# Block transposes of queries and keys written in order, with the strided access moved to their readers

## The chip, the cores and the metric

The kernel runs on one core of one Trainium2 chip. The metric is device time in microseconds (us); lower is better. The core has five engines that work side by side and meet through semaphores: TensorE (PE in the profile; PEld is its loading of the stationary operand), VectorE (DVE), ScalarE (ACT), GpSimd (POOL), and SyncE (SP), which here only issues DMAs. A name with a q behind it (ACTq, POOLq) is the engine's instruction queue.

## The reference

Tokens are 2 x 4096 rows x of 512. Each is normalised (layernorm), goes through an attention block and through a mixture-of-experts block, and the result is x + attention * silu(experts):

```python
qkv = einsum('bsm,mhd->bshd', xn, Wqkv) + bqkv     # 16 heads of 96
q, k, v = split(qkv, 3, axis=-1)                   # (b, s, 16, 32) each
for i in range(0, seq_len, 64):                    # seq_len = q.shape[-2]
    scores = einsum('...hqd,...hkd->...hqk', q[i:i+64], k[:i+64]) / sqrt(d)
    w = softmax(where(causal mask, scores, -1e9))
    out[i:i+64] = einsum('...hqk,...hvd->...hqd', w, v[:i+64])
y = einsum('bshd,hdm->bsm', out, Wout) + bout
...
top_logits, top_idx = top_k(xn @ w_gate, 2)        # 8 experts
inter = silu(h0) * h1                              # by expert, 512 to 256
out = sum over the 2 experts of weight * (inter @ wo)
```

In this layout `q.shape[-2]` is the axis of the 16 heads. So the attention runs within each token, over its 16 heads, with a causal mask by head number: head h sees the heads up to h.

## The kernel before

**Stages.** `prepare` (to about 34 us) builds constants and splits the weights of queries and keys into two 16-bit parts. `attend_and_route` (to about 860 us) makes the attention's weights and chooses experts. `experts` works through 136 tiles of gathered rows. `combine` mixes the experts' results with the attention's output.

**The attention loop.** It runs over 64 tiles of 128 tokens, as 8 turns (u) of 8 steps (s), with one more turn to finish. Each engine has its own instruction order, written out by hand in a `body(u)`; a step works on several tiles at once, each some steps behind the newest. For the newest tile i:

- SyncE loads 128 token rows (`xs`); VectorE (`bn_stats`, L600 to L603) and GpSimd (`rstd`, a power, L460) find the spread, VectorE normalises (L613), SyncE stores the rows.
- One step later TensorE turns the tile by matmuls with the identity (L751), ScalarE takes the high 16-bit part (`xT_hi`, L486), VectorE the low one (`xT_lo`, L618).
- One more step later TensorE computes keys, then queries (L126 bias, L723 to L725) into two PSUM banks of 128 tokens x 512, where a column is head * 32 + dimension, and the narrow side products (value sums and expert logits).
- In the same step VectorE turns both (L631): `v.transpose` turns each block of 32 x 32 on its own. Partition 32g + n, column 32h + d becomes partition 32g + d (token group g, dimension d), with one column for each (token n of the group, head h). **The order of these 512 columns is (t h)**: token outer, head inner, so that the 16 heads of a token stand together and two tokens fill 32 columns, a "block" (BLOCKS = 16). The transpose produces 32 tokens of a head at a time, so its writes step by 16 elements, 64 bytes.
- ScalarE spreads the keys (L498): four ACTIVATEs, one for each token group g of 32 partitions, copy `k_turned` into `k_diag[block, g, 32]`, which is zero elsewhere.
- Two steps later TensorE adds the mask (L759) and, for each of 16 blocks, multiplies the block's 32 columns of `q_turned` (the stationary operand) with the 128 columns of `k_diag` of that block (L763). Four blocks go to the four 32-partition strips of one PSUM bank. Each of these matmuls on 32-bit numbers appears as two records, each with a load.
- VectorE takes the maximum and subtracts it (L608, L610), ScalarE takes the exponential (L491), VectorE sums (L623).

A score row belongs to one token and head, and the 32 columns to two tokens' heads; `mask` leaves a token's own earlier heads and puts a large negative number elsewhere. Once a turn VectorE sums weights for 8 tiles (L566 to L574; `same_token` tells which of the two tokens a row has), and `combine` reorders the rows with a permutation matrix `turn_rows` (L1071 to L1074, four GpSimd copies).

**Once a turn besides.** VectorE chooses the two experts of 8 tiles (steps 1 and 2), sums the weights (step 3) and finds the tokens' places (step 4, L580 to L592). GpSimd scatters token numbers with 16 indirect DMAs (`scatter`, L452) in steps 5, 6 and 7. ScalarE issues the load of one expert's `wi` (1 MB, L513) at step 5, after its wait for `k_turned`; VectorE takes its maximum at step 6 (L650) and waits for the load in its place in the order. GpSimd reduces that over partitions (L464) at step 7, before the last scatters and before the next turn's first `rstd`.

**Order.** The engines' queues are in order: an instruction that waits holds up all behind it on its engine. The waits that matter here: L631 waits for TensorE's keys or queries and for the readers of the buffer (`k_turned` is single, `q_turned` double); TensorE's transposes of xs wait for L613, the scores for `k_diag_ready` and `qt_ready`; L618 waits for ScalarE's L486.

**Preparation.** GpSimd builds `mask` for each of four partition groups by an `affine_select` over 32 x 512 (L218) and one over 32 x 256 (L222), then reduces the maxima of the weights over partitions (L229). VectorE meanwhile builds `same_token` (L251), splits the biases (L257 to L261) and takes the maximum of wq (L265).

## Time and profile before

| | |
|---|---|
| median of 3 runs | 1787.06 us (1783.92 to 1794.67) |
| span of the profiled execution | 1787.2 us |
| PE busy | 1453.6 us (81%) |
| DVE busy | 1056.0 us (59%) |
| ACT busy | 667.7 us (37%) |
| POOL busy | 545.0 us (30%) |

The busy shares are averages over stages with different limits. The page cuts the span into 40 slices of 44.7 us; a digit is the busy share in tenths, PEclk the granted TensorE clock in tenths of full speed:

```profile
PE   0998494948668695950599999999999998999998
DVE  5675483938456575865244444444444444899999
ACT  1443252524233342530244444444444443444443
POOL 2103131221313131314121212121212211888886
PEclk9999696988789796985799999999999999999999
```

The first 18 slices are preparation and attention loop: no engine is busy throughout, and the digits of PE swing between 9 and 4 with the turns. The slices from the 20th are the expert stage, where PE is busy all the time, and the last six are `combine`. How to read the rows further down: a "releaser" is the instruction whose semaphore ended a wait; "issue" is time in which the profile shows nothing that the engine waited for; the number behind a line's op is start and duration in us, and x4 is a count.

### The profile page before, as it was taken

What the parts mean: (1) busy time and instruction counts of PE and PEld (TensorE: products, weight loads), DVE (VectorE), ACT (ScalarE), POOL (GpSimd) and SP (SyncE); (2) the same over time, 40 slices, a digit from 0 to 9 for tenths busy, and PEclk for the clock granted to TensorE, in tenths of its full rate; (3) what the DMA queues carried; (4) which work ended last, traced back from release to release, by engine and by line L of the source; (5) the groups of instructions that cost most, each with busy time, mean ns of one, the idle gap of its engine ahead of it and who ended that gap; (6) DMA issues with size and microseconds to landing.
All of it is one profiled execution on the core that took longest, in us unless ns stands there. A gap on an engine that the chain in (4) does not pass through costs nothing. (4 is left out here: it accounts for less than half of the span.)

```text
span 1787.2 us, 32027 instructions
## 1 busy us (share of the span) xinstructions
PE 1453.6 (81%) x9221; PEld 887.5 (50%) x9285; DVE 1056.0 (59%) x2000; ACT 667.7 (37%) x1141; POOL 545.0 (30%) x568
## 2 busy tenths in 40 slices
PE   0998494948668695950599999999999998999998
PEld 0444252524334352530366666666666664777666
DVE  5675483938456575865244444444444444899999
ACT  1443252524233342530244444444444443444443
POOL 2103131221313131314121212121212211888886
PEclk9999696988789796985799999999999999999999
DMA  2324132232313242410244343434344343688886
GB/s 99 100 66 66 36 84 34 73 50 70 60 47 65 53 76 36 92 20 0 80 115 112 112 116 107 117 106 117 108 115 109 114 114 104 219 259 256 259 260 228
DMA packets 115022, 190.05 MB, mean 106 GB/s; under 512 B 35280, under 2 KB 43472, under 8 KB 114992
## 3 DMA queue, kind: packets, MB, share of 16 engines
q1 hardware_dynamic: 79152, 107.80, 21.0%
q0 software_dynamic: 25216, 69.30, 15.0%
q10 hardware_dynamic: 10624, 12.58, 3.0%
q8 instruction: 15, 0.25, 0.1%
q14 instruction: 15, 0.12, 0.0%
HBM read 120.08 MB, written 69.53 MB: 106 GB/s over the span
## 5 line engine op out<-in xcount | busy, mean ns | idle before, releaser
L861 POOL DMA_INDIRECT xg<-xn_rows_scratch,rows x136 | 128.5, 945 | 525.5 <-PE psum L966 471.2
L498 ACT ACTIVATE k_diag<-k_turned,qk_inv 32x512 f32<-32x512 f32 x256 | 184.0, 719 | 236.7 <-DVE k_turned L631 234.3
L751 PE MATMUL psum<-ident,xs 128*128 128x128 f32 x256 | 48.3, 320 | 224.2 <-DVE xs L613 224.2
L949 PE MATMUL psum<-wi_hi,xgT_hi 128*128 x544 | 206.9, 380 | 0.3 <-DVE xgT_lo L912 0.3
L950 PE MATMUL psum<-wi_lo,xgT_hi 128*128 x544 | 206.8, 380 | 0.0
L951 PE MATMUL psum<-wi_hi,xgT_lo 128*128 x544 | 206.7, 380 | 0.0
L923 DVE SCALAR_TENSOR_TENSOR gated<-th,psum 128x256 f32<-128x256 f32 x136 | 57.3, 422 | 227.5 <-ACT th L894 227.5
L460 POOL TENSOR_TENSOR rstd<-rstd,minus_half 128x1 f32<-128x1 f32 x64 | 35.8, 560 | 479.9 <-DVE rstd L603 412.2
L912 DVE TENSOR_TENSOR xgT_lo<-psum,xgT_hi 128x512 f16<-128x512 f32 x136 | 94.1, 692 | 125.1 <-ACT xgT_hi L877 125.1
L877 ACT ACTIVATE xgT_hi<-psum 128x512 f16<-128x512 f32 x136 | 81.2, 597 | 183.4 <-PE psum L966 183.4
L751 PEld LDWEIGHTS psum<-ident,xs 128*128 128x128 f32 x256 | 31.6, 160 | 225.7 <-DVE xs L613 134.5
L452 POOL DMA_INDIRECT lists_scratch<-number,place x128 | 128.0, 1000 | 50.1 <-issue 41.1
L966 PE MATMUL psum<-ident,xg 128*128 128x128 f32 x544 | 84.1, 278 | 67.5 <-DMA xg<-xn_rows_scratch,rows 67.3
L991 PE MATMUL psum<-wo_hi,iT_hi 128*128 x272 | 132.4, 487 | 1.1 <-ACT iT_hi L883 1.1
L894 ACT ACTIVATE th<-psum,half_inv 128x256 f32<-128x256 f32 x136 | 64.5, 474 | 155.5 <-PE psum L951 155.5
L491 ACT ACTIVATE weight<-weight 128x512 f32<-128x512 f32 x64 | 40.3, 630 | 212.1 <-DVE weight L610 211.8
L966 PEld LDWEIGHTS psum<-ident,xg 128*128 128x128 f32 x544 | 65.8, 141 | 94.5 <-DMA xg<-xn_rows_scratch,rows 68.4
L1219 PE MATMUL psum<-wout_hi,hT_hi 128*128 128x512 f32 x256 | 108.7, 424 | 0.0
L995 PE MATMUL psum<-wo_hi,iT_lo 128*128 x272 | 107.2, 394 | 0.0
L993 PE MATMUL psum<-wo_lo,iT_hi 128*128 x272 | 107.2, 394 | 0.0
L126 PE MATMUL psum<-biases,ones_r 2*128 2x512 f32 x192 | 97.8, 509 | 11.2 <-DVE hT_lo L1165 5.0
L613 DVE TENSOR_SCALAR xs<-xs,mv,rstd 128x512 f32<-128x512 f32 x64 | 45.1, 705 | 103.5 <-POOL rstd L460 103.5
(214 smaller groups left out, 3449.3 us busy)
## 6 DMA issues: line engine op xcount, KB each, us to landing
expert_rows_scratch<-e_out SPq DMA_DIRECT2D x136, 256.0 KB, 3.2
xs<-in_x_rows SPq DMA_DIRECT2D x64, 256.0 KB, 3.1
xn_rows_scratch<-xs SPq DMA_DIRECT2D x64, 256.0 KB, 2.0
xr<-in_x_rows SPq DMA_DIRECT2D x64, 256.0 KB, 4.2
out<-final SPq DMA_DIRECT2D x64, 256.0 KB, 2.5
raw<-in_wi ACTq DMA_DIRECT2D x16, 512.0 KB
raw<-in_wo ACTq DMA_DIRECT2D x8, 512.0 KB, 3.5
rows<-lists_scratch SPq DMA_DIRECT2D x136, 0.5 KB, 2.0
```

The lines of the kernel that those rows point to most:

```text
L126: tensor.matmul(bank[:], sb["ones_r"][rows], sb["biases"][rows], start=True, stop=False)
L452: pool.indirect_dma_start(dram["lists"], IndirectOffsetOnAxis(place[:, k, j:j + 1], 0), number[:, j:j + 1], None).then_inc(scattered, 16)
L498: last = a.activation(k_diag[s % 2][part, :, group, :], k_turned[part, :].rearrange("p (b c) -> p b c", c=GROUP), ACT.Copy, scale=sb["qk_i ...
L861: pool.indirect_dma_start(xg[s][:], None, dram["xn_rows"], IndirectOffsetOnAxis(rows[s][:, 0:1], 0)).then_inc(gathered[s], 16)
L949: m.matmul(banks[2 + o][:], xT_hi[o][:, k, :], weights("wi_hi", e, k), start=k == 0, stop=False)
L950: m.matmul(banks[2 + o][:], xT_hi[o][:, k, :], weights("wi_lo", e, k), start=False, stop=False)
L951: last = m.matmul(banks[2 + o][:], xT_lo[o][:, k, :], weights("wi_hi", e, k), start=False, stop=k == KD - 1)
L966: last = m.transpose(banks[s][:, P * k:P * k + P], xg[s][:, P * k:P * k + P], sb["ident"][:])
L991: m.matmul(banks[6 + s][:], iT_hi[s][:, k, :], weights("wo_hi", e_down, k), start=k == 0, stop=False)
L993: m.matmul(banks[6 + s][:], iT_hi[s][:, k, :], weights("wo_lo", e_down, k), start=False, stop=False)
L995: last = m.matmul(banks[6 + s][:], iT_lo[s][:, k, :], weights("wo_hi", e_down, k), start=False, stop=k == KF - 1)
L1219: m.matmul(out[:], hT_hi[b][:, c, :], w_hi[:, c, :], start=False, stop=False)
```

## The change

Both transposes now write their columns in the order that they are produced, **(h t)**: head outer, token inner. Block b then holds tokens b and b + 16 of a group, and its 32 columns lie 16 elements (64 bytes) apart: `by_token` is the view that reads them, used by ScalarE's four spreading copies and by the score matmuls for the stationary operand. `k_diag` is written as before, and the products have the same shapes; within a block the 32 columns are now in the order (head, token) where they were (token, head). What depends on that order follows: the mask, `same_token`, the halves of `sumsT` that are added, and `turn_rows`.

```diff
@@ prepare, GpSimd
-                g.iota(second[:], pattern=[[0, BLOCKS], [HEADS, 2]], base=0, channel_multiplier=0,
+                g.iota(second[:], pattern=[[0, BLOCKS], [1, 2]], base=0, channel_multiplier=0,
...
-                    pool.wait_ge(consts, n + 1)
-                    first = part[:, :, 0:HEADS]
-                    g.affine_select(out=first, in_=first, compare_op=ALU.is_ge, fill=MASKED, base=HEADS - 1,
-                                    pattern=[[0, BLOCKS], [0, HEADS]], channel_multiplier=-1).then_inc(consts, 1)
-                    n += 2
+                    n += 1
@@ prepare, VectorE
-                st.did(v.tensor_scalar(rowno[:, 1:2], rowno[:, 1:2], HEADS, None, ALU.bitwise_and)); st.wait()
+                st.did(v.tensor_scalar(rowno[:, 1:2], rowno[:, 1:2], 1, None, ALU.bitwise_and)); st.wait()
...
+                st.did(v.tensor_scalar(second[:], sb["same_token"][:], 1.0, -MASKED, ALU.subtract, ALU.mult)); st.wait()
+
+                dve.wait_ge(consts, ZEROED + 3 + GROUPS)
+                by_head = sb["mask"][:].rearrange("p b (h t) -> p (b h) t", t=2)
+                st.did(v.tensor_tensor(by_head, by_head, second[:, 0:1, :].to_broadcast([P, BLOCKS * HEADS, 2]), ALU.add))
@@ attend_and_route
-        sumsT = halves[:, 1].rearrange("p i (t h) -> p i t h", t=2)
+        sumsT = halves[:, 1].rearrange("p i (h t) -> p i h t", t=2)
...
+        def by_token(turned):
+
+            return turned.rearrange("p (c b) -> p b c", b=BLOCKS)
@@ ScalarE, L498
-                                                    k_turned[part, :].rearrange("p (b c) -> p b c", c=GROUP), ACT.Copy,
+                                                    by_token(k_turned[part, :]), ACT.Copy,
@@ VectorE, L574 and L631
-                                           sumsT[:, :, 0, :], sumsT[:, :, 1, :], ALU.add))
+                                           sumsT[:, :, :, 0], sumsT[:, :, :, 1], ALU.add))
...
-                                v.transpose(turned_to.rearrange("p (t h) -> p h t", h=HEADS),
-                                            bank[:].rearrange("p (h d) -> p h d", h=HEADS)).then_inc(ready, 1)
+                                v.transpose(turned_to, bank[:]).then_inc(ready, 1)
@@ TensorE, L763
-                                last = m.matmul(BANK_S[strip, P * c:P * c + P], q_turned[s % 2][:, GROUP * b:GROUP * b + GROUP],
+                                last = m.matmul(BANK_S[strip, P * c:P * c + P], by_token(q_turned[s % 2][:])[:, b],
@@ combine, GpSimd
-                to = turn_rows[:].rearrange("p (g c j t) -> p g c j t", g=GROUPS, c=GROUPS, t=2)
+                to = turn_rows[:].rearrange("p (g t c j) -> p g c j t", g=GROUPS, c=GROUPS, t=2)
```

In the loops no instruction is added, removed or moved; only in the preparation does the order change. GpSimd's order there, as the difference between before and after (mask is the score mask, p_mx and p_mxa the maxima of the weights before and after their reduction over partitions; "ISA" is an instruction without a name):

```order
-L218 AFFINE_SELECT mask<-mask 32x512
-L222 AFFINE_SELECT mask<-mask 32x16x16
-L218 AFFINE_SELECT mask<-mask 32x512
-L222 AFFINE_SELECT mask<-mask 32x16x16
-L229 ISA
-L229 ISA p_mxa<-p_mx 128x1 x2
-L229 ISA p_mxa<-p_mx 128x2
+L218 AFFINE_SELECT mask<-mask 32x512 x4
+L225 ISA
+L225 ISA p_mxa<-p_mx 128x1 x2
+L225 ISA p_mxa<-p_mx 128x2
 L169 UNCONDITIONAL_BRANCH
```

(The piece begins at the third of the four partition groups; the first two read the same.) The four operations over 32x16x16 are gone, and the four over 32x512 stand in a row ahead of the reductions. VectorE's order at the end of the small constants, before the change, with the semaphores that an instruction waits for (bias_in is the DMA of the biases; wi_hi is used as room for the raw weights and biases):

```order
L250 CAST rowf<-rowno 128x1
L251 TENSOR_SCALAR same_token<-second,rowf 128x32 [waits prep_dve_step]
L257 TENSOR_REDUCE bv_sum<-wi_hi 128x32 [waits bias_in]
L258 CAST biases<-wi_hi 96x512
L259 TENSOR_TENSOR wi_hi<-wi_hi,biases 96x512 [waits prep_dve_step]
L260 TENSOR_SCALAR wi_hi<-wi_hi,rowf 96x512 [waits prep_dve_step]
```

And the same place after it:

```order
L246 CAST rowf<-rowno 128x1
L247 TENSOR_SCALAR same_token<-second,rowf 128x32 [waits prep_dve_step]
L248 TENSOR_SCALAR second<-same_token 128x32 [waits prep_dve_step]
L252 TENSOR_TENSOR mask<-mask,second 128x512 [waits consts,prep_dve_step]
L258 TENSOR_REDUCE bv_sum<-wi_hi 128x32 [waits bias_in]
L259 CAST biases<-wi_hi 96x512
L260 TENSOR_TENSOR wi_hi<-wi_hi,biases 96x512 [waits prep_dve_step]
```

Two operations stand ahead of the biases now, and the second waits for GpSimd's mask (consts).

## Rows read from the trace of the kernel before

**Rows 1.** Waits, 100 to 800 us: waiter and releaser; total us, times, longest us.
```profile
DVE e_mx L650 <- DMA raw<-in_wi: 109.0, 7, 22.4
...
DVE xs L613 <- POOL rstd L460: 93.6, 14, 14.0
...
DVE q_turned L631 <- PE psum L725: 6.4, 10, 1.7
```

**Rows 2.** Timeline of TensorE: start us, us, engine, line, op, tiles, count.
```profile
407.56 1.12 PE L751 MATMUL psum<-ident,xs 128*128 128x128 f32 x4 [11.79 <-DVE xs L613]
...
435.09 0.64 PE L751 MATMUL psum<-ident,xs 128*128 128x128 f32 x4
...
443.33 0.63 PE L751 MATMUL psum<-ident,xs 128*128 128x128 f32 x4
```

**Rows 3.** Timeline of VectorE, turn 4.
```profile
434.58 1.07 DVE L631 STREAM_TRANSPOSE q_turned<-psum 128x512 f32<-128x512 f32 x1 [0.43 <-PE psum L725]
...
443.01 0.67 DVE L623 TENSOR_REDUCE total<-weight 128x16 f32<-128x512 f32 x1
443.60 1.03 DVE L631 STREAM_TRANSPOSE k_turned<-psum 128x512 f32<-128x512 f32 x1
444.49 1.01 DVE L631 STREAM_TRANSPOSE q_turned<-psum 128x512 f32<-128x512 f32 x1
...
480.07 2.29 DVE L650 TENSOR_REDUCE e_mx<-raw 128x1 f32<-128x2048 f32 x1 [18.09 <-DMA raw<-in_wi]
```

**Rows 4.** Timelines of ScalarE (first row) and GpSimd, turn 4.
```profile
452.68 0.41 ACTq L513 DMA_DIRECT2D raw<-in_wi  x1
...
450.21 1.21 POOL L452 DMA_INDIRECT lists_scratch<-number,place  x1 [0.87 <-POOL number L446]
...
491.78 0.38 POOL L464 PARTITION_ALL_REDUCE e_mxa<-e_mx  x1 [7.64 <-issue]
```

**Rows 5.** By line: operation and count; duration ns min/median/max, first and last start.
```profile
L631 DVE STREAM_TRANSPOSE k_turned<-psum x64: 1026/1035/1047, 55.4 to 792.5; 128x512 f32<-128x512 f32 x64
...
L608 DVE TENSOR_REDUCE top<-psum x64: 674/681/692, 67.5 to 801.0; 128x16 f32<-128x512 f32 x64
...
L572 DVE STREAM_TRANSPOSE weight<-weight x8: 445/445/445, 139.8 to 807.1; 128x256 f32<-128x256 f32 x8
...
L498 ACT ACTIVATE k_diag<-k_turned,qk_inv x256: 715/720/725, 56.4 to 795.7; 32x512 f32<-32x512 f32 x128
```

**Rows 6.** Groups by line, 100 to 800 us: busy us, mean ns; idle before.
```profile
L491 ACT ACTIVATE weight<-weight 128x512 f32<-128x512 f32 x59 | 37.2, 630 | 198.1 <-DVE weight L610 197.8
...
L486 ACT ACTIVATE xT_hi<-psum 128x512 f16<-128x512 f32 x57 | 33.7, 592 | 1.0
```

**Rows 7.** TensorE: loads of L763, a window (PE, PEld, clock), timeline.
```profile
L763 PEld LDWEIGHTS psum<-k_diag,q_turned x72: 105/110/111, 419.0 to 435.9; 128*32 128x32 f32 x72
...
427.22:427.26 0.04, 0.03 (x4) 0.03 (x5) 1.00 0.00 0
...
426.35 0.10 PEld L723 LDWEIGHTS psum<-side_hi,xT_hi 128*128 128x128 f16 x1
426.38 0.10 PEld L724 LDWEIGHTS psum<-side_lo,xT_hi 128*128 128x128 f16 x1
...
427.23 1.08 PE L763 MATMUL psum<-k_diag,q_turned 128*32 128x128 f32 x32
```

**Rows 8.** Timeline of GpSimd, last turn.
```profile
810.53 1.20 POOL L452 DMA_INDIRECT lists_scratch<-number,place  x1 [3.84 <-DVE place L590]
```

**Rows 9.** Timelines of GpSimd (two rows) and VectorE, preparation.
```profile
10.06 0.51 POOL L222 TENSOR_SCALAR_AFFINE_SELECT mask<-mask 32x256 bf16<-32x256 bf16 x1
...
17.08 0.38 POOL L229 PARTITION_ALL_REDUCE p_mxa<-p_mx  x1 [6.51 <-issue]
...
6.62 1.01 DVE L257 TENSOR_REDUCE bv_sum<-wi_hi 128x32 f32<-128x512 f32 x1 [2.61 <-DMA wi_hi<-in_biases]
...
11.10 2.29 DVE L265 TENSOR_REDUCE p_mx<-wi_hi 128x1 f32<-128x2048 f32 x1
```

More of the change, by code:

```diff
@@ L250, in _ @@
                 st.did(v.tensor_copy(rowf[:, 2:3], rowno[:, 1:2])); st.wait()
-                st.did(v.tensor_scalar(sb["same_token"][:], second[:], rowf[:, 2:3], None, ALU.is_equal))
+                st.did(v.tensor_scalar(sb["same_token"][:], second[:], rowf[:, 2:3], None, ALU.is_equal)); st.wait()
+                st.did(v.tensor_scalar(second[:], sb["same_token"][:], 1.0, -MASKED, ALU.subtract, ALU.mult)); st.wait()
+                dve.wait_ge(consts, ZEROED + 3 + GROUPS)
+                by_head = sb["mask"][:].rearrange("p b (h t) -> p (b h) t", t=2)
+                st.did(v.tensor_tensor(by_head, by_head, second[:, 0:1, :].to_broadcast([P, BLOCKS * HEADS, 2]), ALU.add))
                 dve.wait_ge(bias_in, 64)
@@ L571, in sum_weights @@
                                            sb["same_token"][:].unsqueeze(1).to_broadcast(many), ALU.mult)); st.wait()
-                    st.did(v.transpose(sumsT.rearrange("p i t h -> p (i t h)"),
+                    st.did(v.transpose(sumsT.rearrange("p i h t -> p (i h t)"),
                                        sums.rearrange("p i b t -> p (i b t)"))); st.wait()
                     st.did(v.tensor_tensor(sb["weight_sum"][:, bass.ds(T * u, T), :],
-                                           sumsT[:, :, 0, :], sumsT[:, :, 1, :], ALU.add))
+                                           sumsT[:, :, :, 0], sumsT[:, :, :, 1], ALU.add))
                 def place_tokens(u):
```

## The prediction, made before the changed kernel ran

> **What bounds the kernel now.** I read the busy shares and the granted clock of the page first, then the waits of the attention loop (about 46 to 800 us, 64 tiles of 128 tokens in 8 turns of 8), then one turn in the timeline of each engine. The change touches this loop, the preparation ahead of it, and a few small copies at the start of the last stage. The expert stage and the last stage, from about 860 us on, keep every instruction of their loops, so I move nothing there.
>
> In the loop's waits [rows 1] two entries are long. VectorE waits 109.0 us in 7 turns for the DMA that loads the experts' wi matrix, and 93.6 us for rstd from GpSimd. Against that it waits only 6.4 us for TensorE at the query transpose. The timeline of turn 4 (counted from 0) shows why. TensorE starts a tile at 435.09 and the next at 443.33 [rows 2]: 8.24 us per tile without a gap. VectorE, with its routing work, falls a little behind it: the query transpose of one step waits for TensorE (434.58, 0.43 us idle), that of the next starts at 444.49, 1.2 us after TensorE had the queries [rows 3]. Then ScalarE issues the load of wi at 452.68, GpSimd starts the scatters at 450.21 [rows 4], and VectorE stands still until 480.07 [rows 3]. After that GpSimd needs 7.64 us in which the profile shows no releaser before its all-reduce at 491.78 [rows 4], and more before the next rstd; that is the 93.6 us. So a turn has three pieces: 45 us in which TensorE sets the pace (407.56 [rows 2] to 452.68), a DMA wait of some 27 us, and a GpSimd chain for the rest.
>
> **What the change gives VectorE.** A block transpose of 128x512 now takes 1035 ns, while another VectorE operation that reads 512 columns from PSUM takes 681 ns, and the one transpose that already writes in order (128x256) takes 445 ns [rows 5]. VectorE's slope is (2290 - 681) / (2048 - 512) = 1.05 ns per column, from the maximum over 2048 columns at 480.07 [rows 3]; 445 plus 256 more columns would be 713 ns. So it is the stride and not the transposing that costs: (1035 - 681) / 512 = 0.69 ns per column. With the writes in order I expect about 700 ns. On the engine the next instruction starts 0.89 us after the key transpose (443.60 to 444.49) [rows 3]; with the 0.59 that an ordinary operation of that size takes (443.01 to 443.60) each transpose gives 0.30 us, 128 of them 38 us of VectorE time. The Trainium skill (Vector Engine (DVE) Microarchitecture Reference, measured rates, the SBUF access granule) has 1.054 ns per column for runs and 1.71 when the destination hops at every element; the trace, with its difference of 0.69, agrees with it.
>
> Most of the 38 us is not on the path. Where TensorE sets the pace a faster VectorE only waits longer for it. On the path are these:
> - From the query transpose at 434.58, which waits for TensorE and so does not move, VectorE runs without waiting for TensorE until wi is issued. The tokens' places are ready three transposes later (query, key, query), so the scatters start 0.9 us earlier; the key transpose that releases the issue of wi ends four transposes later, 1.2 us earlier. The landing of wi depends on both. I take 1.05 us per turn, 7 turns: **-7.4**.
> - Turn 0 has no such DMA wait, but its maximum of wi follows a query transpose: **-0.3**.
> - In the tail of the loop, up to the last scatters at 810.53 that wait for VectorE's place [rows 8], two steps with two transposes each are VectorE's own chain: **-1.2**.
>
> The bounds of a transpose: at least 0 saved (if reading PSUM in 32-blocks were the cost), at most 0.35.
>
> **What the change asks of ScalarE.** The four spreading copies per tile read k_turned with a step of 64 bytes, 256 copies in all. One takes 720 ns now [rows 5]. No row shows a strided read on this engine. Lower bound: no change. Upper bound: the whole time of a strided VectorE pass on top, 720 + 1035 = 1755 ns. Nearest is the extra that VectorE pays for the same step: 720 + 354 = 1074 ns, so the four take 4.3 us instead of 2.9. What hides it is TensorE's 8.24 us. The chain that could show it is the loop key transpose, copies, xT_hi, exponential, sum, next key transpose: X + 0.59 + 0.63 [rows 6] + 0.59 (the sum, 443.01 to 443.60) + 0.69 (the transpose in order) + some 0.06 of hand-over = X + 2.56. It passes 8.24 at X = 5.7 us, 1.42 us per copy. Behind the copies on ScalarE stand xT_hi (VectorE's xT_lo waits for it) and the issue of wi, which waits for k_turned and not for the copies to end. In the steps just ahead of wi, where VectorE is late, the room is about a microsecond less. At 4.3 it costs **0**. The Trainium skill (the same page and section) also has 2.50 ns per column on VectorE for a step of 24 words; if that held here, a copy would be an estimated 1.5 us, just over the threshold, and no run here shows it yet.
>
> **What it asks of TensorE.** The score matmuls take q_turned as the stationary operand, 32 columns with the step of 64 bytes. The 32 loads of a tile each take 105 to 111 ns at the full clock, and in the 40 ns from 427.22 four matmuls and five loads are under way [rows 7]: the four strips load side by side. A group of 32 lasts 1.08 us, so a round of four is (1.08 - 0.27) / 7 = 0.116 us. A load's record is mostly latency: 128-column loads of 95 to 98 ns follow one another every 25 ns [rows 7]. A strided load adds 32 x 0.69 = 22 ns to an occupancy well below the round, and hides; only the first of a group is exposed. Lower bound 0. Upper bound: one read after another, 4 x 32 x (1.05 + 0.69) = 223 ns per round. I take 0.05 us per group. It counts where TensorE sets the pace: four steps in each of seven turns and seven in turn 0, 35 in all: **+1.8**.
>
> **Preparation.** GpSimd loses four affine_selects, each 0.50 us plus a hand-over: the mask is ready at 7.8 us instead of 10.57 [rows 9]. VectorE gets a 128x32 and a 128x512 operation and now waits for GpSimd's mask, with the biases and the first maximum of wq queued behind it. 7.85 + 0.65 = 8.5 instead of 6.62, so 1.9 us later, and the maximum is done at 15.3 instead of 13.4. The all-reduce starts at 17.08 after 6.5 us of "issue" following the last affine_select [rows 9]; those would now end at 14.3, so the maximum releases it at 15.4: **-1.7** (between 0 and -2.6). The other edits (a stride of 2 in eight additions, four 128x32 copies in the last stage) cost under 0.5 us together and are taken as 0.
>
> **Sum.** The profiled execution spans 1787.2 us, which is also the median of the three runs (1787.06). 1787.2 - 7.4 - 0.3 - 1.2 + 1.8 - 1.7 = 1778.4.
>
> **Rivals.**
> - *The lead is lost in the DMA wait.* In seven turns it sums to 109.0 us, the longest 22.4 [rows 1], against an average of 15.6; it changes by more than the 1.05 us that I expect to move it. If wi lands when other transfers let it, only preparation and tail stay: 1787.2 - 3.2 + 1.8 = about 1786. Chance 0.16.
> - *Serial weight loads, slower.* If the strips share one read stream, a round takes 0.223 instead of 0.116 us, 8 rounds 0.86 us more per group, 35 groups +30 us where the forecast has +1.8: 1778 + 28 = 1806. It decides from 29 ns per load on, a quarter of the round. Against it: by VectorE's slope even the loads in order would then take 4 x 32 x 1.05 = 134 ns, more than the round that the rows show, and none of the loads under way together is longer than 111 ns. The Trainium skill (Advanced Engine Details and Errata, Memory Cachelines) says that accesses that each meet another 16-byte line are penalised, without a number for weights; that speaks for some cost on both readers. Chance 0.09.
> - *ScalarE becomes the bound, slower.* From 1.42 us per copy the loop is longer than TensorE's step. At 1.6 us, between that and the upper bound, it is 8.96 us, 0.72 more in 35 steps (+25), and the lead of 7.4 is gone: 1778 + 32 = 1810. That a strided pass would have to cost ScalarE more than twice what it costs VectorE (0.70 us on top of a copy against 0.35) speaks against it. Chance 0.09.
> - *More of the 38 us is on the path.* If VectorE set the pace in more steps than I read, 0.3 us x 2 in all 64 steps: down to 1787 - 40 = 1747. The 6.4 us of waits for TensorE at only 10 places [rows 1] leave it some room, but TensorE's gapless 8.24 us speaks against it. Chance 0.07.
>
> The forecast has 0.59. **Range.** 1764 to 1800 takes in the forecast, the lost lead and the lower ends of the slow cases. About 1% is what a measurement of this kernel can tell from no change. Faster by over 1% (below 1769): 0.07 plus a good draw of the DMA waits, 0.14. Slower (above 1805): most of the two slow rivals, 0.14. Within: 0.72.
>
> **What would show it.** Transposes at 690 to 710 ns; copies at 1.0 to 1.2 us with xT_lo not waiting for ScalarE; the score group at 1.1 us; TensorE's step still 8.24 to 8.3; from the first to the last issue of the paced stretch (tile start 407.56 to wi at 452.68 now) about 1.2 us less; all-reduce at 15.4. Copies above 1.4 us or a group above 1.5 us would prove the forecast wrong, as would VectorE's waits for TensorE not growing.

## The result, and the profile after

The changed kernel takes 1740.7 us, the median of 4 runs (1733.0 to 1751.33), beside 1786.72 us for the kernel before in the same session (4 runs): ratio 0.974, interval 0.970 to 0.979. The forecast was 1778.4 us with a range of 1764 to 1800, so the time lies 23 us below the range, and the gain of 46 us is five times the 8.8 us forecast.

The page of the changed kernel: span and busy times.

```profile
span 1741.1 us, 32022 instructions
...
PE 1450.8 (83%) x9221; PEld 889.5 (51%) x9285; DVE 1021.8 (59%) x2002; ACT 783.9 (45%) x1141; POOL 543.1 (31%) x564
```

VectorE lost 34 us of work (1056.0 before) and ScalarE gained 116 (667.7 before). The saved time lies in the attention loop alone: its last spreading copies start at 749.2 us where they started at 795.7, that is 46.5 us of the 46.1 by which the span shrank.

The operations themselves came out close to the sizes forecast. Changed kernel, by line: count, duration ns min/median/max, first and last start.

```profile
L636 DVE STREAM_TRANSPOSE k_turned<-psum x64: 699/705/718, 55.3 to 744.9; 128x512 f32<-128x512 f32 x64
L636 DVE STREAM_TRANSPOSE q_turned<-psum x64: 666/716/719, 58.4 to 745.5; 128x512 f32<-128x512 f32 x64
```

```profile
L503 ACT ACTIVATE k_diag<-k_turned,qk_inv x256: 1141/1163/1337, 56.1 to 749.2; 32x512 f32<-32x512 f32 x128
```

```profile
L767 PEld LDWEIGHTS psum<-k_diag,q_turned x2048: 131/139/178, 66.3 to 752.3; 128*32 128x32 f32 x187
```

Against [rows 5] a transpose is 330 ns shorter and a copy 443 ns longer; against [rows 7] a load is 29 ns longer. What the loop waits for has changed far more. Waits of the changed kernel from 100 to 800 us: waiter and releaser; total us, times, longest.

```profile
DVE xs L618 <- POOL rstd L465: 67.0, 13, 13.4
...
DVE e_mx L654 <- DMA raw<-in_wi: 56.0, 6, 12.1
...
DVE stats L605 <- DMA xs<-in_x_rows: 33.5, 6, 10.8
...
DVE q_turned L636 <- PE psum L729: 15.6, 21, 1.4
...
DVE e_mx L654 <- issue: 10.6, 1, 10.6
```

The last row is the wait for wi of turn 7: the profile names no releaser there, but ahead of this instruction the program waits for wi alone. So the seven waits for wi fell from 109.0 to 66.6 us, and the wait for rstd from 93.6 to 67.0 [rows 1]; a new one, for the token rows, is 33.5 us (1.5 before). The three together fell from 204.1 to 167.1, by 37 us: most of the gain, in waits on instructions that the change does not touch. Turn 4 shows how. Timelines of the changed kernel, TensorE's tile starts, then VectorE, ScalarE's queue, SyncE's queue and GpSimd: start, duration, engine, line, operation, count.

```profile
408.68 0.64 PE L755 MATMUL psum<-ident,xs 128*128 128x128 f32 x4
416.96 0.64 PE L755 MATMUL psum<-ident,xs 128*128 128x128 f32 x4
```

```profile
442.00 2.29 DVE L654 TENSOR_REDUCE e_mx<-raw 128x1 f32<-128x2048 f32 x1 [7.81 <-DMA raw<-in_wi]
```

```profile
425.21 0.94 ACTq L518 DMA_DIRECT2D raw<-in_wi  x2
```

```profile
426.05 0.34 SPq L425 DMA_DIRECT2D xs<-in_x_rows  x1
```

```profile
422.99 1.21 POOL L457 DMA_INDIRECT lists_scratch<-number,place  x1 [0.87 <-POOL number L451]
...
453.02 0.38 POOL L469 PARTITION_ALL_REDUCE e_mxa<-e_mx  x1 [6.95 <-issue]
```

TensorE has 8.28 us per tile (8.24 before). From the issue of wi to its maximum it is now 16.8 us; in [rows 3, 4] it was 27.4. Over turns 1 to 7 that piece sums to 130.4 us (18.5, 16.7, 19.8, 16.8, 21.1, 17.9, 19.6) where it was 174.4 (32.0, 24.6, 26.3, 27.4, 22.7, 19.1, 22.3): 44 us of the 46. The paced piece in front of it (to wi's issue) fell by 13 us, the piece behind it rose by 9. In that last piece GpSimd's all-reduce comes 13 us later after the maximum than before, summed over the seven turns, so from wi's issue to the all-reduce the gain is 31 us (36.2 us per turn on average before, 31.8 after).

In the paced piece the forecast lead is to be seen. Windows of turn 4, the kernel before and the changed one: the first step and the rest, up to wi's issue. Columns: window and its length, busy us (instructions) of PE, PEld, DVE, ACT and POOL, granted clock, DMA share, GB/s.

```profile
407.56:418.19 10.63, 10.27 (x74) 5.40 (x76) 10.02 (x15) 4.55 (x7) 0.55 (x1) 0.76 0.20 74
418.19:452.68 34.49, 33.77 (x335) 18.08 (x340) 31.93 (x73) 17.06 (x26) 6.83 (x8) 1.00 0.24 76
```

```profile
381.94:391.73 9.79, 9.43 (x74) 5.16 (x76) 9.19 (x15) 6.35 (x7) 0.56 (x1) 0.83 0.34 88
391.73:425.21 33.48, 32.90 (x319) 17.50 (x319) 29.68 (x73) 24.43 (x26) 6.59 (x8) 1.00 0.25 78
```

The rest, at the full clock in both, is 1.01 us shorter: the lead. The first step comes after TensorE stood idle for 11.79 and 10.68 us; its granted clock is 0.76 and 0.83, so part of it runs at 1.2 GHz, and it is 0.84 us shorter. Over seven turns the first steps give 5.5 of the 13 us, and the clock can account for no more than that in this piece.

One row of the kernel before, SyncE's timeline, was not read for the prediction:

```profile
452.63 0.34 SPq L420 DMA_DIRECT2D xs<-in_x_rows  x1
```

There the load of a tile's token rows goes out 0.05 us ahead of wi, at 452.68 [rows 4]. It is released by TensorE; wi's issue is released by VectorE's key transpose. Making VectorE earlier put wi 0.84 us **ahead** of the token load. The DMA queues show what that does in the 3.6 us after wi's issue. Columns: packets that start in the window, MB, and the time that these packets take, in whole, as a share of the window on 16 engines (so it can pass 100%); q10 is ScalarE's queue (wi), q1 SyncE's (tokens), q0 GpSimd's (the lists). Kernel before, 452.70 to 456.30:

```profile
q1 hardware_dynamic: 11, 0.02, 62.6%
q0 software_dynamic: 32, 0.00, 0.7%
```

Changed kernel, 425.22 to 428.82:

```profile
q10 hardware_dynamic: 405, 0.41, 74.8%
```

Before, no packet of wi starts in these 3.6 us, and eleven of the token load take 0.626 x 16 x 3.6 = 36 us. The first eight of them take all but 0.2 us of that, 1.12 x 16 x 2 / 8 = 4.5 us each. Kernel before, 452.70 to 454.70, then from 453.90 to 456.19, when no packet of any queue starts:

```profile
q1 hardware_dynamic: 8, 0.02, 112.0%
```

```profile
DMA packets 0, 0.00 MB, mean 0 GB/s; under 512 B 0, under 2 KB 0, under 8 KB 0
```

After, 405 packets of wi start in the 3.6 us and none of the token load. Turn 4 is typical: in turns 2 to 7 wi's first packet starts 3.6 to 4.3 us after its issue in the kernel before, and 1.1 us after it in the changed one. Turn 1 is the exception. There wi already went 0.08 us ahead before the change, its first packet started after 1.1 us, and yet the maximum came 32.0 us after the issue, the longest of all. Being first does not by itself make every turn short.

The packets are not the whole wait either. In turn 4 of the kernel before the last packet of wi starts at 471.9, and the maximum follows at 480.07. The queues in between, 472.10 to 480.00:

```profile
q1 hardware_dynamic: 23, 0.03, 4.3%
q0 software_dynamic: 80, 0.00, 1.3%
```

On average of turns 1 to 7 wi's last packet starts 14.4 us after the issue before and 11.9 us after the change, and the maximum comes 10.6 and 6.7 us behind that. So about 2.5 of the 6.3 us per turn lie in the packets and the rest behind the last one.

### The profile page after: what moved, and what is told of

Its sections match the earlier page's. It is cut to its first block and busy times, and to the rows that moved or that the text cites. A ratio compares the mean times of both kernels' runs of the same rounds, so it can differ in the third digit from the quotient of the medians.

```text
span 1741.1 us, 32022 instructions
## 1 busy us (share of the span) xinstructions
PE 1450.8 (83%) x9221; PEld 889.5 (51%) x9285; DVE 1021.8 (59%) x2002; ACT 783.9 (45%) x1141; POOL 543.1 (31%) x564
## 5 line engine op out<-in xcount | busy, mean ns | idle before, releaser
L503 ACT ACTIVATE k_diag<-k_turned,qk_inv 32x512 f32<-32x512 f32 x256 | 300.1, 1172 | 174.0 <-DVE k_turned L636 171.6
L1112 ACT ACTIVATE hT_hi<-psum 128x512 fp32r<-128x512 f32 x64 | 38.3, 598 | 152.6 <-PE psum L1211 152.6
L1225 PE MATMUL psum<-wout_hi,hT_lo 128*128 128x512 f32 x256 | 102.1, 399 | 0.0
```

Source lines behind the costliest of these rows:

```text
L503: last = a.activation(k_diag[s % 2][part, :, group, :], by_token(k_turned[part, :]), ACT.Copy, scale=sb["qk_inv"][part])
L1225: last = m.matmul(out[:], hT_lo[b][:, c, :], w_hi[:, c, :], start=False, stop=c == HC - 1)
```

## The experiments

Ratios are against the kernel before on the same chip in the same session (its median was 1768.55 us for both runs of part 1 and the first of parts 2 and 3, 1771.55 for the second of parts 2 and 3 and for part 4, 1788.58 for part 5 and the first of part 6, and 1803.77 for the last), so ratios are compared and not times. **Theory D** says that the order on the DMA engines is the cause: while the lists' transfers are running, wi's load is fast when it goes ahead of the token load and slow when it is behind. **Theory F** says that two loads issued at the same moment hinder each other, whatever their order. **Theory G** says that the lists' transfers cost the same wherever they lie. The other theories are told in the expectations themselves. "To the maximum" is the time from wi's issue to VectorE's maximum, mean of turns 1 to 7 (24.9 us before, 18.6 after). It spreads widely from turn to turn, and each figure is from one execution; the four kernels with the lists in their place in which wi isn't clearly ahead of the token load have 22.0 to 24.9 us.

**1. The two halves of the change.** Only the writes:

```diff
-                                v.transpose(turned_to.rearrange("p (t h) -> p h t", h=HEADS),
-                                            bank[:].rearrange("p (h d) -> p h d", h=HEADS)).then_inc(ready, 1)
+                                v.transpose(turned_to, bank[:]).then_inc(ready, 1)
```

> The kernel before with the transposes writing in order and nothing else changed: the readers stay as they were and so read columns in the wrong order, the mask too, so the scores are not the reference's; all instructions and sizes are those of before. Theory A (the gain comes through VectorE: the issue of wi moves 1.2 us ahead, past the load of xs on SyncE, which TensorE paces, and the DMA wait shrinks by 6 us per turn): the transposes take 0.70 us, wi is issued at least 0.5 us before the xs load that it now shares its moment with, issue of wi to its maximum falls from 24.9 to about 18.5 us on average, and the time is 1741 +- 10 us. Theory B (the strided readers, by their SBUF accesses or by ScalarE's other timing, change the DMA wait): issue to maximum stays near 25 us and the time is 1787 - 12 = 1775 us or more.

Measured 1725.72 us, ratio 0.976 (0.969 to 0.983), 15.3 us to the maximum. (The readers are left as they were, so that each token's heads are mixed in another order.) Only the readers:

```diff
-                                                    k_turned[part, :].rearrange("p (b c) -> p b c", c=GROUP), ACT.Copy,
+                                                    by_token(k_turned[part, :]), ACT.Copy,
...
-                                last = m.matmul(BANK_S[strip, P * c:P * c + P], q_turned[s % 2][:, GROUP * b:GROUP * b + GROUP],
+                                last = m.matmul(BANK_S[strip, P * c:P * c + P], by_token(q_turned[s % 2][:])[:, b],
```

> The kernel before with the two strided readers and nothing else changed: the transposes write with the stride as before, so the readers take wrong columns and the scores are not the reference's. Theory A: copies at 1.16 us and loads at 139 ns as in the changed kernel, no gain: wi is issued at the same moment as the xs load, its wait stays near 25 us, the time is 1787 to 1795 us. Theory B: the wait falls to about 18.5 us and the time to about 1750 us.

Measured 1771.87 us, ratio 0.999 (0.995 to 1.003), 22.0 us to the maximum. The writes bring all of it, and the strided readers, 116 us more of ScalarE's time, cost nothing that can be measured.

**2. The order alone, with no faster transpose.** In the kernel before, the token load of step 7 is held back by a later semaphore, first by 3.6 us:

```diff
-                            after(sp, turned, i - XBUFS + 1)
+                            after(sp, hi_ready if s == 7 else turned, i - XBUFS + 1)
```

> The kernel before, results unchanged, with one wait of SyncE moved: the load of xs for step 7 waits for hi_ready in place of turned, so it goes out some 3.5 us after wi and no longer together with it. Theory A (the order of the two issues decides the wait for wi): issue to maximum falls from 24.9 to 17 to 19 us, the time to 1745 +- 10 us with VectorE's transposes as slow as before. Theory C (it is not the order against the xs load but wi's distance to the scatters, 2.2 us instead of 2.5, or the earlier moment itself): no change, 1787 +- 6 us, issue to maximum near 25 us.

Measured 1774.48 us, ratio 1.002 (0.999 to 1.005). To the maximum it fell to 16.2 us, as theory A (D by another name) wants, but its 1745 us was missed: the tokens themselves now came late. GpSimd's all-reduce stands in its order behind the rstd of just these tokens, so it needs both loads: from wi's issue it came after 35.1 us, where the kernel before has 36.2. Waits of this kernel, 100 to 800 us:

```profile
DVE stats L600 <- DMA xs<-in_x_rows: 56.0, 8, 11.3
DVE e_mx L650 <- DMA raw<-in_wi: 47.6, 7, 14.8
```

Then by about 1 us:

```diff
-                            after(sp, turned, i - XBUFS + 1)
+                            if s == 7:
+                                sp.wait_ge(scores_done, T * u + 3)
+                            else:
+                                after(sp, turned, i - XBUFS + 1)
```

> The kernel before, results unchanged, with one wait of SyncE changed: the load of xs for step 7 waits for scores_done of TensorE's next matmul group in place of turned, about 1.1 us later, so that it follows the issue of wi by about 1 us as it does in the changed kernel, with VectorE as slow as before. Theory D (what matters is that the issue of wi comes clearly before that of xs, but the xs load not so late that it is itself held up, as it was at 3.6 us): wi's issue to its maximum plus that to the all-reduce falls from 36.2 us per turn on average to about 31, the time by 7 x 5 = 35 us, ratio 0.98. Theory E (it is wi's moment against the scatters, 2.2 us behind the first one and not 2.5, or the earlier places of the tokens): no change, ratio 1.00.

Measured 1745.61 us, ratio 0.985 (0.977 to 0.992): 26 us gained by making one 256 KB load of each turn **later**, with no instruction faster. ScalarE's and SyncE's queues, turn 4, then the DMA queues from 439.38 to 442.98, then the waits:

```profile
439.36 0.94 ACTq L516 DMA_DIRECT2D raw<-in_wi  x2
```

```profile
440.33 0.34 SPq L423 DMA_DIRECT2D xs<-in_x_rows  x1
```

```profile
q10 hardware_dynamic: 416, 0.42, 63.4%
```

```profile
DVE stats L603 <- DMA xs<-in_x_rows: 53.5, 10, 10.1
DVE e_mx L653 <- DMA raw<-in_wi: 38.6, 7, 16.2
```

The packets of wi move at once, as in the changed kernel: 14.9 us to the maximum, and 31.5 to the all-reduce, near the 31 that theory D had. Wi is still issued 2.47 us behind the first list DMA, as in the kernel before, so its distance to the lists (theories C and E) isn't what gained.

**3. The change without the order.** In the changed kernel, wi's issue waits for the same semaphore as the token load, about 0.9 us more; nothing else changes:

```diff
                             after(act, wo_lo_ready, u)
+                            act.wait_ge(turned, T * u + 6)
```

> The changed kernel, results unchanged, with the issue of wi held until TensorE has turned the tile that also releases the xs load, so that the two go out together again, as before the change (0.9 us later than in the changed kernel). Theory A: issue to maximum goes back from 18.6 to about 25 us in seven turns, the time to 1741 + 7 x 7 = 1785 us. Theory C: only the 0.9 us per turn are lost, 1741 + 6 = 1747 us, with issue to maximum at 18 to 19 us.

Measured 1768.42 us, ratio 0.999 (0.996 to 1.002): the whole gain is gone, for 0.9 us per turn, with 22.8 us to the maximum and 34.9 to the all-reduce. Queues and VectorE, turn 4, and the DMA queues from 442.98 to 446.58:

```profile
442.96 0.43 ACTq L519 DMA_DIRECT2D raw<-in_wi  x1
```

```profile
442.98 0.34 SPq L425 DMA_DIRECT2D xs<-in_x_rows  x1
```

```profile
467.85 2.29 DVE L655 TENSOR_REDUCE e_mx<-raw 128x1 f32<-128x2048 f32 x1 [16.74 <-DMA raw<-in_wi]
```

```profile
q1 hardware_dynamic: 35, 0.07, 53.7%
```

Again no packet of wi (q10) in 3.6 us. To tell the order from the coincidence, wi was put clearly behind the token load, 1.3 us in turn 4 (444.87 and 443.55):

```diff
+                            act.wait_ge(scores_done, T * u + 3)
                             for k in range(2):
```

> The changed kernel, results unchanged, with the issue of wi held until TensorE's next score group, about 1.9 us later than in the changed kernel, so that the load of xs goes out first by about 1 us. Theory D: the packets of wi stand behind those of xs and of more scatters, issue to maximum about 24 us, the time that of the kernel before or some us more, ratio 0.995 to 1.01. Theory F (only the coincidence of the two issues is bad, either order apart from it is good): ratio 0.98.

Measured 1772.16 us, ratio 1.001 (0.998 to 1.005), with 22.2 us to the maximum and a wait for wi of 107.9 us. Apart is no better than together: theory F falls. What counts is that wi is first, as long as the tokens aren't much later for it (part 2).

**4. Without the lists.** The 16 indirect DMAs a turn and the waits for them are left out of both kernels (the experts then read lists that nobody wrote):

```diff
-                    for j in range(part * 3, min(T, part * 3 + 3)):
-                        for k in range(2):
-                            pool.indirect_dma_start(dram["lists"], IndirectOffsetOnAxis(place[:, k, j:j + 1], 0),
-                                                    number[:, j:j + 1], None).then_inc(scattered, 16)
```

> The kernel before with the 128 indirect DMAs that write the token lists left out, and the waits for them; the lists keep zeros, so every expert row is token 0 and the result is not the reference's. Everything that GpSimd issues in steps 5 to 7 but rstd and the all-reduce is gone. All theories that blame the transfers: wi's issue to its maximum falls from 24.9 to about 11 us as in turn 0, where there are no scatters, and about 14 us per turn go, plus some 17 us of the tail's scatters and their landing: ratio about 0.92. Against it would stand a wait that stays above 18 us.

> The same omission in the changed kernel: the result is not the reference's. Theory D: without scatters the order of wi and xs is worth little, so the change gains only VectorE's lead of 1 us per turn, its tail and nothing else: 8 to 15 us less than the kernel before without scatters. If instead the change is worth 40 us here too, the gain has nothing to do with the scatters.

Measured 1576.60 us (0.891, 0.883 to 0.898) for the kernel before and 1574.57 us (0.889, 0.882 to 0.896) for the changed one: a difference of 2 us, less than the spread of the runs (1575 to 1581 and 1569 to 1577), where theory D expected 8 to 15. To the maximum it is 7.9 and 8.7 us, and VectorE has no wait for wi left in either. By line, the spreading copies of the two, first and last start at the end:

```profile
L490 ACT ACTIVATE k_diag<-k_turned,qk_inv x256: 715/720/724, 56.1 to 611.7; 32x512 f32<-32x512 f32 x128
```

```profile
L495 ACT ACTIVATE k_diag<-k_turned,qk_inv x256: 1142/1163/1327, 55.0 to 604.6; 32x512 f32<-32x512 f32 x128
```

In the profiled executions the loop ends 7.1 us earlier, near the prediction's -7.4; the medians of the whole can't confirm it. 184 of the 195 us that the lists cost the kernel before lie ahead of the last spreading copies. In the kernel before without lists, wi and a token load still go out together (437.04 and 436.99), and it costs nothing. DMA queues from 437.00 to 440.60:

```profile
q10 hardware_dynamic: 490, 0.50, 39.1%
q1 hardware_dynamic: 144, 0.26, 23.9%
```

Here 144 token packets take 0.239 x 57.6 us = 13.8 us, 0.10 us each, where the first eight took 4.5 us with the lists under way. So neither load is slow by itself, nor are the two together.

**5. The lists elsewhere.** Both kernels, 4 of the list DMAs at step 7 and 6 each at steps 0 and 1 of the next turn:

```diff
+                        if s < 2 and in_range(u - 2, NB):
+                            scatter(u - 2, False, range(2 + 3 * s, 5 + 3 * s))
...
-                        if s >= 5 and in_range(u - 1, NB):
-                            scatter(u - 1, s - 5)
+                        if s == 7 and in_range(u - 1, NB) and not (isinstance(u, int) and u == NB):
+                            scatter(u - 1, True, range(2))
```

> The changed kernel with the order of GpSimd's 16 list transfers of a turn changed: before the weight load's wait there are none of them; 4 are issued after the second all-reduce, at step 7, 6 each at steps 0 and 1 of the next turn (in the last turn all 16 at step 5, as before). Nothing is left out. The theory that the weight load (wi) is slow because its packets share the rings with the lists' 4-byte packets (theory D, with the order on the rings as what the change won) expects wi's issue to VectorE's maximum at 9 to 13 us where the changed kernel has 18.5, so 5 to 7 us off each of 7 turns, 35 to 50 us: 1690 to 1710 us, ratio 0.95 to 0.96 against the kernel before. If the lists' transfers cost the same wherever they lie (theory G: it is their GpSimd work and the traffic itself, paid on the path in any place), the time stays within 1% of the changed kernel, 1725 to 1760 us, ratio 0.975 to 0.99, and the output projection's weights, loaded at step 1, or the wait for the lists at step 4 show the waits instead.

> The same move of the lists' transfers on the kernel before: 4 at step 7, 6 each at steps 0 and 1 of the next turn. Nothing is left out. Theory D expects wi's issue to maximum to fall from 25 us to 9 to 14 us and the change to be worth little once the lists' packets are away from the weight load: within 10 us of the changed kernel with the same move, both near 1700 us, ratio about 0.96. Theory G expects the gap between the two to stay at 30 to 45 us (ratio of this one about 1.00 to the kernel before, the other's 0.975).

Measured 1788.67 us (0.999, 0.996 to 1.002) and 1788.48 us (1.001, 0.998 to 1.004). Both theories missed in part. As theory D wants, wi is fast (9.6 us to the maximum in the changed kernel, 8.0 in the other, and no wait for wi stands among VectorE's any more) and the change is worth nothing once the lists are away from wi. But 1700 us was wrong: as theory G wants, the wait comes back, now for the tokens, and larger than its 1725 to 1760 us had it. The gap of 30 to 45 us between the two kernels, which G expected to stay, is gone. Waits of the changed and of the old kernel with the lists moved:

```profile
DVE stats L609 <- DMA xs<-in_x_rows: 91.8, 7, 17.1
```

```profile
DVE stats L604 <- DMA xs<-in_x_rows: 92.9, 7, 18.1
```

**6. How much lead.** The changed kernel with the token load another 1 us later, by the same edit as in 2:

> The changed kernel with the token load that SyncE issues at step 7 held back until the scores of the third tile of this turn are done, about 1 us more, so about 1.9 us behind wi's issue instead of 0.9 us. Theory D in its form 'being ahead of the token load is all there is' expects no further gain: 1735 to 1748 us, ratio 0.972 to 0.98, as the changed kernel. The form 'each us of lead is worth more' expects a further 1 to 3 us a turn: 1715 to 1735 us. If the token load's own lateness counts (in the run with the load 3.6 us behind wi the second pass waited for it), the time rises towards 1755 us.

Measured 1748.85 us, ratio 0.980 (0.973 to 0.987), with the token load 2.15 us behind wi in most turns where it was 0.85. The wait for wi fell on to 37.9 us (from 66.6) and that for the tokens rose to 70.8: no further gain, and the interval overlaps that of the changed kernel.

Last, the changed kernel with the lists started behind wi's issue instead of 2.2 us ahead of it, and dealt out as 4, 6 and 6 (the 2 us that were meant came out as 4.1 in turn 4):

```diff
-                    for j in range(part * 3, min(T, part * 3 + 3)):
+                    for j in range(max(0, part * 3 - 1), part * 3 + 2):
...
+                        if s == 5 and not (isinstance(u, int) and u in (0, NB)):
+                            pool.wait_ge(scores_done, T * u + 3)
```

> The changed kernel with GpSimd's list transfers of a turn started about 4 us later, about 2 us behind the weight load's (wi's) issue instead of 2.2 us ahead of it (GpSimd waits at step 5 until the scores of the third tile of the turn are done), and dealt out as 4, 6 and 6 over steps 5, 6 and 7 where it was 6, 6 and 4. Nothing is left out. The theory that the time is set by what is already on the rings when wi's packets arrive expects wi's issue to VectorE's maximum to fall from 18.5 us to 10 to 13 us, and the all-reduce to follow it by 4 to 6 us; of that some is given back in the token load of step 7, which now meets the lists' packets. Net 0 to 6 us off a turn: 1700 to 1745 us, ratio 0.95 to 0.975. The theory that the lists' transfers cost the same wherever they lie expects the gain in the maximum to come back in waits for the token load and for rstd: 1740 to 1790 us, ratio 0.975 to 1.00, as when they were moved to steps 7, 0 and 1.

Measured 1744.48 us beside 1803.77 us for the kernel before, ratio 0.970 (0.966 to 0.973); the changed kernel has 0.974 (0.970 to 0.979) on another chip. It is the lowest ratio of all, but the intervals overlap, so whether it beats the changed kernel stays open. To the maximum it is 12.4 us and to the all-reduce 25.6. The first theory of the expectation had both the maximum and the ratio; the second, that the lists cost the same anywhere, had 0.975 to 1.00 and is missed. Turn 4, the queue of ScalarE, the first list DMA and VectorE's maximum; then the waits:

```profile
419.61 0.94 ACTq L520 DMA_DIRECT2D raw<-in_wi  x2
```

```profile
423.70 1.20 POOL L457 DMA_INDIRECT lists_scratch<-number,place  x1 [0.87 <-POOL number L451]
```

```profile
432.28 2.24 DVE L656 TENSOR_REDUCE e_mx<-raw 128x1 f32<-128x2048 f32 x1
```

```profile
DVE stats L607 <- DMA xs<-in_x_rows: 71.7, 10, 18.8
...
DVE xs L620 <- POOL rstd L465: 53.3, 15, 5.7
...
DVE stats L607 <- issue: 23.2, 2, 12.8
```

The wait for wi is gone, and of its 66.6 us some 38 came back as waiting for tokens; with the last row, two waits at the same place for which the profile names no releaser, it is 61.

## Why the prediction was wrong, point by point

- **Transposes, 700 ns:** right (705 and 716). So was the reading that the stride costs, not the transposing: (1035 - 705) / 512 = 0.64 ns per column. The Trainium skill (Vector Engine (DVE) Microarchitecture Reference, measured rates, the SBUF access granule) has 1.71 ns per column for a destination that hops 4 KiB at every element against 1.054 in order, 0.66 more. The trace agrees with that row; the step here is 64 bytes, and the page's row for a small step, 24 words (2.50), doesn't fit it.
- **Lead of 1.05 us per turn, -7.4:** this is the step that failed. The lead exists: 1.01 us in turn 4, and without the lists the loop is 7.1 us shorter. But its effect on the DMA wait was taken as one to one ("The landing of wi depends on both"). The runs show that 0.9 us decides which of two loads is first: from wi's issue to the maximum 44 us went in seven turns. Take the order away and the ratio is 0.999 (part 3); give the order alone, with the token load 1 us late, and it is 0.985 (part 2), 26 us of the 46; with that load 3.6 us late it is 1.002. Of the 20 us between the two the forecast's lead (7.4, 0.3 and 1.2) would be 8.9; the rest lies within the intervals of the two ratios, and no run shows a cause for it.
- **Turn 0, -0.3, and tail, -1.2:** right in size. The all-reduce of turn 0 comes at 100.85 instead of 101.12, and from the last spreading copy to the last turn's first list DMA it is 13.8 us (749.2 to 762.97) where it was 14.8.
- **Rival "the lead is lost in the DMA wait":** it named the right place, and that the wait "changes by more than the 1.05 us that I expect to move it", but drew only the loss from it, with 0.16. The seven waits, from 9.8 to 22.4 us, called for a range that is open on both sides.
- **Rival "more of the 38 us is on the path":** its time, 1747, is near the result by luck, for another reason. VectorE's waits for TensorE at the query transpose rose from 6.4 to 15.6 us and TensorE's step stayed at 8.28 us, so VectorE did not set the pace.
- **ScalarE at 0:** right, though a copy takes 1163 ns and not 1074. The strided read costs 0.87 ns per column, more than the 0.69 of a strided VectorE write, and stays below the 1420 ns at which the prediction's loop would pass TensorE's step. The readers alone cost nothing (0.999).
- **Weight loads, +1.8:** a load is 29 ns longer, not 22. That is where the serial rival was to decide from, yet the group of 32 still takes 1.11 us (1.08 before), TensorE's step moved by 0.04 us, and the readers alone are not slower. The rival falls.
- **Preparation, -1.7:** it was -0.3. Timelines of the changed kernel, GpSimd and VectorE:

```profile
16.82 0.38 POOL L225 PARTITION_ALL_REDUCE p_mxa<-p_mx  x1 [9.06 <-issue]
```

```profile
11.87 2.29 DVE L266 TENSOR_REDUCE p_mx<-wi_hi 128x1 f32<-128x2048 f32 x1
```

The mask was done 2.8 us earlier and the maximum at 14.2, but the all-reduce came at 16.82 instead of 17.08 [rows 9]: the "issue" time grew from 6.51 to 9.06 us. It does not run from the last affine_select, as the step supposed; what ends it the trace doesn't show.

Left of the gain is the amount. That the order against the token load costs or gives tens of us is shown by parts 2 and 3, that it needs the lists by part 4. Why the first token packets take 4.5 us each, why a wait of the same order can differ by 15 us from turn to turn (9.6 to 25.5 us to the maximum in the run of part 2 with 1 us), and why the maximum comes 10.6 us behind the last packet of wi in the kernel before and 6.7 in the changed one, isn't shown. The Trainium skill (DMA: Bandwidth & Descriptors, Queues, rings and completion order) says that the 16 engines are shared by all queues and that the semaphore write that ends a transfer lands only after every earlier write of that engine, in any queue. That agrees with the 8 us in turn 4 in which only packets of other queues move and the maximum still waits, with wi going fast with the lists behind it (part 6), and with the token load inheriting the wait; no run separates this from the slow packets.

## What to carry to other kernels

Where a long wait ends on a DMA that shares its engines with another transfer, look for what is issued within a microsecond of it on every queue, and ask which engine paces each issue: a change that makes one engine a microsecond faster can swap two transfers, and the swap can be worth far more than the microsecond. Add a wait up from the timeline too: where the profile names no releaser, it stands in the row "issue". Such a wait is not a fixed cost, so give it a range open on both sides, and try the order by itself (one semaphore wait) before making anything faster. Moving scattered small writes out of one load's way helps only if no other load is waited for in the new place.

## What the runs showed of the hardware

- Leaving out 128 indirect DMAs of 128 numbers each saved 195 us of 1772 (part 4), though their packets take 0.7% of the DMA engines' time in the window of the kernel before above. GpSimd's busy time falls by 127 us with them; how much of the 195 is that and how much waits of others isn't separated.
- The first eight 2 KB packets of a load took 4.5 us each beside the lists (turn 4 before; in the first run of part 3, 89.7% of 16 engines over 2 us, 3.6 us each), the packets of the same load without the lists 0.10 us. For 2.3 us no packet of any queue started.
- The wait for a load can go on for 8 us after its last packet has started, while other queues' packets move (turn 4 before).
- A ScalarE copy that reads 32-bit numbers with a step of 64 bytes costs 1163 ns for 512 columns, in order 720; a TensorE load of 32 such columns 139 ns, in order 110, which loads under way side by side hide.
